# A four-block graph network: three folds turned into transpositions, reciprocals of the end graphs spread by TensorE, and another order of the steps

## The edit

Three of the five folds of a graph (Chebyshev 2 and 1, and the last layer's) become four transpositions each (`turn_up`), and VectorE adds the two halves; it reads them from the bank with `half`, and the last layer's go through a copy `t_last`. Chebyshev fold 3 and the fold of the third layer, which multiply with weights, stay as they were. VectorE keeps the Chebyshev sums unscaled (`z1`, `z2`) and scales once, and GpSimd has one subtraction where it had three operations in `cheb_f0`; it makes `d_half` in `roots` instead of `d_root`. For the first and the last graph the reciprocals are transposed by TensorE into a bank and copied by ScalarE; the other graphs keep the DMA. The last graph gets filler matmuls before two products. The value bias is added with a matrix `pick_bf` that has ones in three rows, and the rows are set with fewer instructions. All four lists of steps are new: `last_prop` and `last_fold` have age 3, and the second attention layer's steps come later in a round. VectorE's setting of bias rows is now a step at the end of its list.

```diff
+HEAD_ROUNDS = 1
+TAIL_ROUNDS = 0
+LAST_AGE = 3
...
     "tensor": """
-        turn1.2-2 turn2.2-2 queries.1-1 turn_a0-0 turn3.2-2 turn_a1-0 keys.1-1 attend.2-2
-        turn_a2-0 turn_a3-0 scores0.1-1 scores1.1-1 cheb_ht-0 mlp1-2 scores2.1-1 cheb_weights-0
-        turn0.1-1 scores3.1-1 turn1.1-1 mlp2-2 values.1-1 cheb_prop3-0 turn2.1-1 turn3.1-1
-        mlp3-2 cheb_fold3-0 attend.1-1 cheb_prop2-0 queries.2-1 gcn_prop-2 cheb_fold2-0 keys.2-1
-        gcn_fold-2 cheb_prop1-0 scores0.2-1 cheb_fold1-0 values.2-1 scores1.2-1 scores2.2-1
-        turn0.2-1 last_prop-2 enc_ht-0 scores3.2-1 last_fold-2 encode-0""".split(),
+        last_prop-3 turn_a0-0 turn_a1-0 queries.1-1 last_fold-3 turn2.2-2 turn_a2-0 turn_a3-0
+        turn3.2-2 keys.1-1 cheb_ht-0 spread_inv.2-2 attend.2-2 cheb_weights-0 scores0.1-1
+        scores1.1-1 values.1-1 cheb_prop3-0 scores2.1-1 scores3.1-1 cheb_fold3-0 mlp1-2
+        turn0.1-1 turn1.1-1 cheb_prop2-0 mlp2-2 turn2.1-1 turn3.1-1 cheb_fold2-0 mlp3-2
+        spread_inv.1-1 attend.1-1 cheb_prop1-0 queries.2-1 cheb_fold1-0 keys.2-1 gcn_prop-2
+        scores0.2-1 gcn_fold-2 values.2-1 scores1.2-1 scores2.2-1 enc_ht-0 turn0.2-1 scores3.2-1
+        encode-0 turn1.2-1""".split(),
...
+        def by_dma(g):
+
+            return 0 < g.n < B - 1
+        def sent(g, a):
+            return sum(by_dma(Graph(0, n)) for layer in range(2) for n in range(B)
+                       if (n, layer) < (g.n, a))
+        def by_pe(g, a):
+            return 2 * g.n + a - sent(g, a)
...
+        def half(ps, a):
+
+            return ps.rearrange("p (i a c) -> p i a c", a=2, c=C)[:, :, a, :]
...
+            def copy_inv(g, a):
+                if by_dma(g):
+                    return
+                act.wait_ge(inv_ready, by_pe(g, a) + 1)
+                sc.activation(inv_row[:], turn_ps[1][:], ACT.Copy).then_inc(inv_copied, 1)
...
             def cheb_fold2(g):
 
                 dve.wait_ge(prop_ready, 3 * g.n + 2)
-                dve_pre.add(ve.tensor_tensor(tmp[:], rows(pre_ps[:, 1, :]), over_blocks(d_m2[:]), ALU.mult))
                 dve.wait_ge(dve_pre.sem, dve_pre.so_far())
-                ve.tensor_tensor(c1[:], tmp[:], e1[:], ALU.add).then_inc(c_ready, 1)
+                dve_pre.add(ve.tensor_tensor(z1[:], half(pre_ps[:, 1, :], 0), e1[:], ALU.add))
+                dve.wait_ge(dve_pre.sem, dve_pre.so_far())
+                dve_pre.add(ve.tensor_tensor(z1[:], half(pre_ps[:, 1, :], 1), z1[:], ALU.add))
+                dve.wait_ge(dve_pre.sem, dve_pre.so_far())
+                ve.tensor_tensor(c1[:], z1[:], over_blocks(d_m2[:]), ALU.mult).then_inc(c_ready, 1)
                 dve.wait_ge(c_ready, 2 * g.n + 2)
                 split_u("pre", dve_pre, c1)
-                if first(g):
-                    set_bias_rows(1)
 
             def cheb_fold1(g):
 
                 dve.wait_ge(prop_ready, 3 * g.n + 3)
-                dve.wait_ge(f0_done, g.n + 1)
+                dve.wait_ge(diff_done, g.n + 1)
+                dve_pre.add(ve.scalar_tensor_tensor(tmp[:], z_diff[:], 2.0, half(pre_ps[:, 1, :], 0),
+                                                    ALU.mult, ALU.add))
                 dve.wait_ge(dve_pre.sem, dve_pre.so_far())
-                dve_pre.add(ve.tensor_tensor(tmp[:], rows(pre_ps[:, 1, :]), over_blocks(d_neg[:]), ALU.mult))
+                dve_pre.add(ve.tensor_tensor(tmp[:], half(pre_ps[:, 1, :], 1), tmp[:], ALU.add))
                 dve.wait_ge(dve_pre.sem, dve_pre.so_far())
+                dve_pre.add(ve.tensor_tensor(tmp[:], tmp[:], over_blocks(d_neg[:]), ALU.mult))
+                dve.wait_ge(dve_pre.sem, dve_pre.so_far())
+                dve.wait_ge(cheb_taken, 3 * g.n + 3)
                 ve.tensor_tensor(x1[g.slot][:], tmp[:], f0[:], ALU.add).then_inc(x1_done, 1)
...
             def attend(g, a):
                 to = h3_t if a else h2_t[g.slot]
                 dve.wait_ge(pv_ready, 2 * g.n + a + 1)
-                dve.wait_ge(inv_spread, 16 * (2 * g.n + a + 1))
+                if not by_dma(g):
+                    dve.wait_ge(inv_copied, by_pe(g, a) + 1)
+                    ve.tensor_tensor(to[:], turn_ps[0][:], inv_row[:], ALU.mult).then_inc(attended, 1)
+                    return
...
                 dve.wait_ge(last_ready, g.n + 1)
-                dve_post.add(ve.scalar_tensor_tensor(last[:], rows(post_ps[:]), 0.5, x3[:],
+                dve_post.add(ve.tensor_copy(t_last[:], half(post_ps[:], 0)))
+                dve.wait_ge(dve_post.sem, dve_post.so_far())
+                dve_post.add(ve.tensor_tensor(t_last[:], half(post_ps[:], 1), t_last[:], ALU.add))
+                dve.wait_ge(dve_post.sem, dve_post.so_far())
+                dve_post.add(ve.scalar_tensor_tensor(last[:], t_last[:], 0.5, x3[:],
                                                      ALU.is_gt, ALU.add))
                 dve.wait_ge(dve_post.sem, dve_post.so_far())
 
                 dve.wait_ge(x_out_free[g.slot], 1 + 16 * g.round)
-                ve.scalar_tensor_tensor(x_out[g.slot][:], rows(post_ps[:]), 0.0, last[:],
+                ve.scalar_tensor_tensor(x_out[g.slot][:], t_last[:], 0.0, last[:],
                                         ALU.mult, ALU.add).then_inc(out_done, 1)
...
+            IDLE_AT_END = {"gcn_prop": 19, "last_prop": 20}
...
+            def keep_busy_at_end(g, step):
+                if g.n == B - 1:
+                    pe.wait_ge(biased, 8 * B)
+                    spare(IDLE_AT_END[step])
...
+            def turn_up(t, ready, bank):
+                pe.wait_ge(y_copied[t], ready)
+                for i in range(RB):
+                    mm = te.transpose(bank[:, i * P:(i + 1) * P], y_t[t][:, i * P:(i + 1) * P], ident[:])
+                return mm
...
             def cheb_fold(k):
-                by = cheb_ws[:, K - 1, :] if k == 1 else fold
-
                 def f(g):
                     keep_busy(g, f"cheb_fold{K - k}")
-                    fold_up("pre", 3 * g.n + k, pre_ps[:, 1, :], by).then_inc(prop_ready, 1)
+                    up = turn_up if k > 1 else partial(fold_up, by=cheb_ws[:, K - 1, :])
+                    up("pre", 3 * g.n + k, pre_ps[:, 1, :]).then_inc(prop_ready, 1)
...
+            def spread_inv(g, a):
+                if by_dma(g):
+                    return
+                pe.wait_ge(inv_done, 2 * g.n + a + 1)
+                pe.wait_ge(pt_copied, 8 * g.n + 4 * a + 4)
+                for i in range(RB):
+                    mm = te.transpose(turn_ps[1][:, i * P:(i + 1) * P],
+                                      inv_total[:, i:i + 1].to_broadcast([P, P]), ident[:])
+                mm.then_inc(inv_ready, 1)
...
             def gcn_prop(g):
 
+                keep_busy_at_end(g, "gcn_prop")
                 propagate("post", g, 2 * g.n + 1, post_ps[:], own=True)
 
             def gcn_fold(g):
                 fold_up("post", 2 * g.n + 1, post_ps, gcn_ws).then_inc(gcn_ready, 1)
 
             def last_prop(g):
+                keep_busy_at_end(g, "last_prop")
                 propagate("post", g, 2 * g.n + 2, post_ps[:])
 
             def last_fold(g):
-                fold_up("post", 2 * g.n + 2, post_ps).then_inc(last_ready, 1)
+                turn_up("post", 2 * g.n + 2, post_ps).then_inc(last_ready, 1)
```

More of the change, by code:

```diff
@@ L15 @@
 from contextlib import ExitStack
+from functools import partial
 import numpy as np
@@ new lines @@
+    "scalar": """
+        exp2.1-2 mlp1-3 copy_pt0.1-2 copy_pt1.1-2 exp3.1-2 cheb_copy2-1 mlp2-3 copy_pt2.1-2
+        copy_pt3.1-2 copy_inv.1-2 row_sum0-0 row_sum1-0 cheb_copy1-1 queries.2-2 keys.2-2
+        row_sum2-0 gcn_copy-3 values.2-2 exp0.2-2 enc_ht-1 exp1.2-2 row_sum3-0 copy_pt0.2-2
+        encode-1 copy_pt1.2-2 exp2.2-2 last_copy-3 copy_at0-0 copy_at1-0 exp3.2-2 queries.1-1
+        copy_at2-0 copy_pt2.2-2 copy_pt3.2-2 copy_at3-0 keys.1-1 cheb_ht-0 values.1-1
+        copy_inv.2-2 exp0.1-1 cheb_copy3-0 exp1.1-1""".split(),
@@ L57 @@
+    "vector": """
+        stats_gcn-3 attend.1-2 norm_gcn-3 cheb_fold1-1 stats_enc-1 mask0.2-2 gcn_fold-3
+        norm_enc-1 stats_last-3 mask1.2-2 enc_ht-1 norm_last-3 mask2.2-2 mask3.2-2 stats_cheb-0
+        split_at0-0 split_at1-0 invert.2-2 norm_cheb-0 split_at2-0 last_fold-3 split_at3-0
+        cheb_ht-0 cheb_weights-0 mask0.1-1 mask1.1-1 attend.2-2 mask2.1-1 cheb_fold3-0 mask3.1-1
+        invert.1-1 cheb_fold2-0 mlp3-2 bias_rows.1-0 bias_rows.2-0""".split(),
     "gpsimd": """
-        norm_enc-1 norm_cheb-0 split_qk.1-1 mask_bias-1 add_cheb_bias-0 roots-0 cheb_u3-0
@@ L59 @@
-        more_roots-0 norm_gcn-2 split_qk.2-1 cheb_f0-0 add_mlp_bias-1 norm_last-2""".split(),
+        more_roots-1 cheb_f0-1 norm_gcn-3 add_mlp_bias-2 split_qk.2-2 norm_enc-1 norm_last-3
+        norm_cheb-0 roots-0 add_cheb_bias-0 split_qk.1-1 cheb_u3-0 mask_bias-1""".split(),
 }
-FIRST = {
+HEAD = {
     "tensor": """
@@ L68 @@
         row_sum0-0 row_sum1-0 row_sum2-0 cheb_ht-0 row_sum3-0 copy_at0-0 copy_at1-0 copy_at2-0
```

(103 more changed lines are left out.)

77 lines of the change are left out of this document (34 added, 43 removed).

## The program it belongs to

```python
h = relu(layernorm(x)); x = x + cheb(h, adj)        # T0..T3 of L = I - d*adj*d, times weight[k], + bias
h = relu(layernorm(x)); x = x + attention_net(h, adj)
h = relu(layernorm(x)); x = x + relu(d1*(adj + I)*d1 @ (h @ kernel))
h = relu(layernorm(x)); t = adj @ h; x = x + where(t > 0.5, t / t, t * 0.0)

def attention_net(x, mask):
    h1 = tanh(x @ enc_w + enc_b)
    h2 = att(h1, mask, ...); h3 = att(h2, mask, ...)
    z = relu(concat(h2, h3) @ w1 + b1); z = relu(z @ w2 + b2); return z @ w3 + b3

def att(h, mask, ...):
    v, q, k = tanh(h @ wv + bv), tanh(h @ wq + bq), tanh(h @ wk + bk)
    p = softmax((q @ k.T) * mask - 9e15 * (1 - mask))
    return p @ v
```

## Where the time went without the edit

| what | value |
|---|---|
| median of 3 runs | 815.5 us (814.39 to 816.0) |
| profiled execution | 816.79 us, span 814.7 us |
| TensorE matmul busy | 754.9 us (93%) |
| VectorE busy | 542.0 us (67%) |
| ScalarE busy | 425.8 us (52%) |
| GpSimd busy | 364.7 us (45%) |
| mean granted TensorE clock | 0.982 |
| chain that ended last | PE 64%, DVE 23%, issue 5%, ACT 3%, DMA 2%, POOL 2% |

### One profiled run, no edit

The page is one execution under the profiler, slowest core; times in us unless marked ns, Lnnn a source line. Parts: engine busy times, 40 slices in busy tenths (PEclk is TensorE's granted clock), DMA queues, the critical chain, the costliest instruction groups (busy, mean ns, idle before and its releaser), DMA issues.

```text
span 814.7 us, 11514 instructions
## 1 busy us (share of the span) xinstructions
PE 754.9 (93%) x3752; PEld 531.3 (65%) x3752; DVE 542.0 (67%) x1631; ACT 425.8 (52%) x897; POOL 364.7 (45%) x492
## 2 busy tenths in 40 slices
PE   8787999999999999999999999999999999999745
PEld 4455676767776676767767676776667676775523
DVE  3765668577767858687776857776785768774521
ACT  3163837455572836556482745557283655546310
POOL 4253544354455435355454435446553535542200
PEclk9998999999999999999999999999999999999995
DMA  6100203002020302103020201203020210001010
GB/s 183 44 10 5 72 14 77 15 20 72 1 80 13 77 14 44 48 8 84 0 79 14 79 14 20 72 8 81 5 79 13 43 50 8 26 0 21 14 19 6
DMA packets 38539, 31.22 MB, mean 38 GB/s; under 512 B 24656, under 2 KB 26192, under 8 KB 38480
## 3 DMA queue, kind: packets, MB, share of 16 engines
q1 hardware_dynamic: 37488, 30.26, 14.7%
q10 hardware_dynamic: 992, 0.23, 0.1%
HBM read 28.32 MB, written 2.16 MB: 37 GB/s over the span
## 4 chain that ended last, share of the span: by engine, by line
PE 64%; DVE 23%; issue 5%; ACT 3%; DMA 2%; POOL 2%; POOLq 0%; SPq 0%; DVEq 0%; ACTq 0%
PE pre_ps L1039 8%; PE post_ps L1039 8%; PE turn_ps L1164 7%; PE turn_ps L1156 5%; PE qkv_ps L1107 4%; PE qkv_ps L1112 4%; PE post_ps L1056 3%; PE score_ps L1141 3%; PE score_ps L1142 3%; PE score_ps L1138 3%; DVE h_t L887 2%; PE pre_ps L1056 2%; PE pre_ps L998 2%; PE pre_ps L1007 2%; PE post_ps L1173 2%
## 5 line engine op out<-in xcount | busy, mean ns | idle before, releaser
L655 ACT ACTIVATE negz<-negz,negmax 128x512 f32<-128x512 f32 x128 | 92.5, 722 | 116.4 <-DVE negmax L873 115.9
L1164 PE MATMUL turn_ps<-pt,v_n 128*128 128x512 f32 x256 | 117.7, 602 | 1.0 <-ACT pt L662 1.0
L614 ACT ACTIVATE y_t_pre<-pre_ps 128x512 f32<-128x512 f32 x48 | 28.7, 597 | 137.5 <-PE pre_ps L1039 137.5
L865 DVE TENSOR_TENSOR score_ps<-score_ps,a_nat 128x512 f32<-128x512 f32 x128 | 89.0, 695 | 15.8 <-PE score_ps L1142 14.7
L873 DVE CUSTOM_DVE_ANT_0 negz<-score_ps,gate 128x512 f32<-128x512 f32 x128 | 88.5, 692 | 4.8 <-POOL gate L535 0.5
L1039 PE MATMUL pre_ps<-at_hi,u_pair_pre 128*128 128x512 f32 x192 | 85.8, 447 | 3.1 <-DVE u_pair_pre L792 2.6
L464 POOL TENSOR_TENSOR rstd_pre<-vareps_pre,nhalf 128x4 f32<-128x4 f32 x32 | 35.3, 1102 | 116.6 <-DVE vareps_pre L754 115.1
L541 POOL TENSOR_TENSOR q_lo<-q_t,q_hi 128x512 fp32r<-128x512 f32 x32 | 40.8, 1275 | 100.2 <-ACT q_t L632 100.2
L1039 PE MATMUL post_ps<-at_hi,u_pair_post 128*128 128x512 f32 x128 | 61.2, 478 | 26.1 <-DVE u_pair_post L792 26.1
L1164 PEld LDWEIGHTS turn_ps<-pt,v_n 128*128 128x128 f32 x256 | 46.1, 190 | 57.5 <-issue 45.9
L464 POOL TENSOR_TENSOR rstd_post<-vareps_post,nhalf 128x4 f32<-128x4 f32 x32 | 36.0, 1125 | 96.1 <-DVE vareps_post L754 96.0
(11 more groups left out here) (155 smaller groups left out, 1690.2 us busy)
## 6 DMA issues: line engine op xcount, KB each, us to landing
a_nat<-in_adj SPq DMA_DIRECT2D x15, 1024.0 KB, 5.9
inv_row<-inv_d SPq DMA_DIRECT2D x32, 256.0 KB, 4.1
x_in<-in_x SPq DMA_DIRECT2D x16, 128.0 KB, 2.2
out<-x_out SPq DMA_DIRECT2D x16, 128.0 KB, 1.9
a_nat<-in_adj SPq DMA_DIRECT2D x4, 256.0 KB, 4.7
inv_d<-inv_total SPq DMA_DIRECT2D x32, 2.0 KB, 1.6
cheb_ws<-in_L_gnn_weight ACTq DMA_DIRECT2D x2, 64.0 KB, 3.5
att_w<-in_L_gnn_a_wv SPq DMA_DIRECT2D x2, 64.0 KB, 3.9
```

The lines of the kernel that those rows point to most:

```text
L655: sc.activation(probs[:, i, :], negz[:, i, :], ACT.Exp, bias=negmax[:, i:i + 1], scale=-1.0, accum_out=total[:, i:i + 1]).then_inc(probs_d ...
L865: ve.tensor_tensor(score_ps[i % 2][:], score_ps[i % 2][:], a_nat[s][:, i, :], ALU.mult)\
L1164: mm = te.matmul(turn_ps[0][:], v_n[a][:, j * P:(j + 1) * P], pt[:, j, :], start=(j == 0), stop=(j == RB - 1))
```

## On the chip

The edit saved 1.5% of the run time.

The kernel after the change takes 802.76 us (median of 4 runs, 801.41 to 803.6) against 815.39 us before; the ratio is 0.9845 with an interval of [0.9826, 0.9863]. That is 12.6 us faster, where about 33 us were forecast, and outside the range of 770 to 797 us. One execution of all that follow, of the kernel with the last Chebyshev fold made twice, took 2592 us instead of about 802 us and is left out, and its trace with it.

The account below looks back on a forecast made before the run. The prediction took TensorE, busy 44.68 of 46 us, to set the pace of steady rounds. It summed 815.5 - 23.7 (folds) - 5 (reciprocals) - 4 (fillers) = 782.8 and predicted 782 us, range 770 to 797 us.

Parts of the forecast that it names:

- Direction: Whole kernel: faster by over 0.2% with a chance of 0.94, within 0.2% 0.02, slower by over 0.2% 0.04.
- what leaves TensorE there leaves the time: Steady rounds: TensorE, busy 44.68 of 46 us, sets the pace, so work removed from it shortens the time.
- the folds' whole saving: Three changed folds: 192 float32 matmuls costing 50.7 us become transpositions costing 27.0 us, saving 23.7 us, 1.5 per graph.
- a new wait: Steady rounds: the one exception named, a wait of TensorE that takes the saving back; no size given.
- I let the two cancel: New order: closing 1.3 us of TensorE idle per round is offset by longer VectorE chains and a thinner end.
- a thinner end: Last graph: the new order leaves more of its work to the end, a cost given no size of its own.
- strongest way to a slower kernel: New order: longer chains and later attention expose about 2.3 us of waits per round, 37 us over 16, about 820 us.
- The price of a transposition: Changed folds: a 128x128 transposition is one record and costs 0.140 us, so 192 take 27.0 us.
- filler matmuls that keep the clock up: Last 25 us, granted clock 0.62: fillers in waits cost nothing and are worth about 4 us.
- the reciprocals through TensorE: End: two waits for attended rows, 2.6 + 2.4 us, hang on the DRAM round trip; nearly 5 us go.

## Looking back

### Why the prediction was wrong

**Direction: right.** The kernel became faster, by 12.6 us, ratio 0.9845.

**The step that failed: "what leaves TensorE there leaves the time".** The prediction took a TensorE that is busy 44.7 of 46 us as the bound of every round and booked the folds' whole saving, 23.7 us, to the end. It named a new wait as the one thing that could take the saving back, and put nothing in the sum for it. The saving is there in TensorE's instructions (50.7 us became 29.9), but the round went from 46.45 to only 45.78 us. With the old folds put back into the new order a round takes 46.15 us and the kernel 807.2 us, so the transposed folds are worth 0.37 us per round, about 5 us over 14 rounds, of the 1.3 us by which they shorten TensorE. This is the main cause of the miss, 19 of its 20 us, and it lies in where the folds stand:

- The last Chebyshev fold stands between the queries and the keys of the second layer. The keys wait until ScalarE has read the queries' bank twice; from queries to keys it is 2.38 us with the long fold and 2.37 us with the short one. With its four transpositions made twice the kernel took 802.2 us, no more than the 802.8 us of the change.
- The last layer's fold stands ahead of adjacency transpositions that wait for VectorE to empty the banks. It is 0.40 us shorter, and 0.32 us are waited away before the next attention product. Made twice, it cost 0.01 us per round (803.3 us).
- The second Chebyshev fold has no such wait behind it: with what follows it takes 0.46 us less. Made twice, it cost 0.45 us per round, and the time rose to 808.7 us. Only this fold's saving reached the end whole.
- VectorE's part took back 0.16 us per round: without the added sums of the second halves a round is 45.62 us and the kernel takes 798.0 us. It was hardly the sums: one operation of VectorE, the output's, took 1.26 us in place of 0.42 us because its operands lay in SBUF while GpSimd worked, and it stands ahead of an operand that TensorE waits for. With that operation at 0.42 us and all sums in place a round took 45.65 us.

The idle time that a trace shows as 3% of a round is thus not what is left to lose: it is where chains through other engines pass TensorE, and work taken away ahead of such a point turns into wait. TensorE's idle time grew from 1.3 to 2.5 us per round, 0.5 us of it by the folds and 0.7 us by the new order. The list of steps in the diff had shown the fold between queries and keys.

**"I let the two cancel", of the new order.** The prediction set what the new order closes against what its longer VectorE chains and a thinner end cost, and put nothing in the sum. With the old folds the new order gives 0.30 us per round, about 4 us. More important, the folds depend on it: in the old order the new folds made the kernel 831.0 us, 17.2 us slower than before, with 2.02 us of wait per round for the last product's operand where there were 1.15. The prediction's strongest way to a slower kernel blamed the new order: longer VectorE chains that expose 2.3 us per round and a time of 820 us. That loss is real, but it is the old order that has it. The thinner end cost nothing that can be seen: from the last graph's first adjacency transposition to its last attention product it was 87.9 us and is 88.0 us, though one of the waits that the reciprocals shortened, by 1.6 us, lies in it.

**A term that was not in the sum: the first round.** It took 45.1 us where it had taken 42.9, 2.3 us more, with a granted TensorE clock of 0.81 from 37 to 82 us where it had been 0.93. With nearly the same work it took 42.9 us at 0.89 and 41.0 us at 0.96. The clock there differs between kernels and also between executions of one kernel; why it is lower in one than in another is open.

**The price of a transposition.** The prediction took the busy time of other transpositions, 0.140 us each and 27.0 us for the 192; measured were 29.9 us, 0.156 us each, so this size was off by 2.9 us. The Trainium skill, page "TensorE: Matmul & The Clock Gate", Part 4, gives about 275 ns for a 128x128 transposition in one kernel's context. The trace agrees with the duration, 275 to 279 ns in float32, but they overlap, and four of them take 0.44 us from start to start.

**The end.** About 4 us were forecast from filler matmuls that keep the clock up, and nearly 5 us from the reciprocals through TensorE. Products with the adjacency at the end of the kernel before, in TensorE's timeline:

```profile
787.55 1.10 PE L1185 MATMUL post_ps<-w_s,z_t 128*128 128x64 f32 x8 [0.78 <-ACT z_t L670]
793.54 0.80 PE L1039 MATMUL post_ps<-at_hi,u_pair_post 128*128 128x512 f32 x1 [4.89 <-DVE u_pair_post L792]
794.13 0.63 PE L1039 MATMUL post_ps<-at_lo,u_pair_post 128*128 128x512 f32 x1
```

And after:

```profile
774.02 1.12 PE L1258 MATMUL post_ps<-h_t,w_s 128*128 128x512 f32 x2 [0.79 <-DVE h_t L937]
...
778.69 1.10 PE L1270 MATMUL post_ps<-w_s,z_t 128*128 128x64 f32 x8 [0.78 <-ACT z_t L715]
779.84 4.05 PE L1036 MATMUL score_ps<-ones_row,ones_bf 128*128 128x512 bf16 x18
784.68 0.50 PE L1107 MATMUL post_ps<-at_hi,u_pair_post 128*128 128x512 f32 x1 [0.79 <-DVE u_pair_post L836]
785.01 0.39 PE L1107 MATMUL post_ps<-at_lo,u_pair_post 128*128 128x512 f32 x1
```

After 4.9 us of idle time the granted clock had fallen (0.62 over the last 25 us), and a product's matmul took 0.63 us; with 4.05 us of fillers in that gap it stays at 1.00, and one takes 0.39 us. From the last MLP matmuls to the end it was 814.7 - 787.55 = 27.2 us and is 801.7 - 778.69 = 23.0 us, about what was forecast. No run left the fillers out, so their share in this is inferred, and they do not cover every gap: in the trace of the kernel without the second halves, which has the same fillers, the clock fell to half at 775.0 us, 0.95 us before they began, and stayed there for 3.4 us. The reciprocals through TensorE cut the two waits for the attended rows from 2.6 and 2.4 to 0.8 us each, 3.4 us, not nearly 5: a wait for VectorE's multiplication stays.

The terms as measured: over 13 rounds the folds -4.6 and the order -4.0 us (with the old folds in the new order these rounds take 600.4 us, between 604.5 and 595.9), the start -0.7, the first round +2.3 and the end -6.1, which is -13 us against the -33 that were forecast. What of the 4.1 us wait for `k_lo` and the 18.8 us wait behind a mask could be had was not tried.

### What to carry to other kernels

In a software pipeline where one engine is 97% busy, price a saving by its place: find the next wait of that engine behind the instructions. If the chain that it waits for started ahead of them, on other engines, that chain ends when it did before, and the saving turns into wait. Making the changed instructions twice is a cheap test of it, and the place can be read beforehand from the list of steps. A change of work and a change of order should be judged together: here the new work in the old order cost 17 us and in the new order the kernel gained 13. When stretches of two traces are compared, both ends have to be the same step for the same graph, and the granted clock in them has to be read first: it moved the first round by up to 4 us.

### What the runs showed of the hardware that was not expected

Three of VectorE's operations without a PSUM operand were held up while GpSimd's subtractions ran: 1280 and 1258 ns in place of 425 for 128x256 elements, and 0.69 us in place of 0.17 for one of 128x4. In the old order the first two took 424 and 426 ns (GpSimd was idle beside the first of them there), but another one, beside `k_lo`, took 1170 ns. With an operand in PSUM they took 424 ns in the new order as well. Not every operation in SBUF was held up: an aggregation of 128x6 elements took its 0.38 us beside `k_lo`. The Trainium skill, page "SBUF — State Buffer", section "SBUF: two separate sides", calls the port pair that VectorE and GpSimd share an exclusive lock: whichever starts first, a GpSimd operation or a VectorE operation with two SBUF inputs or in a 2-port mode, has it for its whole instruction. The traces agree: the multiplication that took 1.31 us began 0.23 us behind GpSimd's subtraction and ended 0.27 us behind its end. Of the 1.7 us per round of such delay only 0.13 to 0.16 us reached the time, all from the output's operation; behind the other one VectorE had to wait 0.81 us for the scores anyway.
